# Steps of 12, 10 and 10 pairs instead of 8 in an attention kernel for recommendation

## The diff under test

A layer of a tile is now done in six steps of 12, 10, 10, 12, 10 and 10 pairs (468 or 390 columns), 18 steps a tile and 288 in all. The score regions in PSUM stand 171 apart instead of 256 where a half of a step has six pairs. The transposes of the probabilities go through a permuted identity (closed_up), so that each leaves its 78 wanted columns together and six fit in a bank. The embedding transposes, up to two in a step, go to X0 at the start of the step; the product into X1 runs first, and the one into X0 waits until ScalarE has copied them out. ScalarE does the ReLU of the last layer too, and the multiply by the linear weights follows on VectorE out of SBUF. The exponential stands between the two copies of the head products. Probabilities have one buffer instead of two, values two instead of three, the halves of x four instead of five; the transposed embeddings are a ring of 28 chunks. Dense chunks come one or two to a step over 15 steps, and the second dense layer in one step. Gathers of one to three fields are in every step, those with shuffles too.

```diff
-    UP = 8
-    C = UP * F
-    UL = NP // UP
+    PAIRS = [12, 10, 10, 12, 10, 10]
+    FIRST_PAIR = [0] + list(itertools.accumulate(PAIRS))[:-1]
+    G = max(PAIRS)
+    C = G * F
+    UL = len(PAIRS)
...
-    VS = 3
-    PS = 2
-    XS = 5
+    SP = 171
+    VS = 2
+    XS = 4
...
+    CHUNKS_AT = [1, 1, 1, 2, 1, 1, 2, 1, 1, 2, 1, 1, 2, 1, 1]
...
-    NEXT = 17
-    FIELDS_AT = [2, 2, 2, 2, 3, 2, 2, 2, 0, 2, 0, 2, 0, 2, 2, 0, 2, 2, 2, 0, 2, 2, 2, 2]
-    FIRST_FIELDS_AT = 3 * [4] + 5 * [3] + [0, 2, 0, 2, 2, 0, 2, 2, 2]
-    SHUFFLE_AT = {8: 0, 10: 1, 12: 2, 15: 3, 19: 4}
+    NEXT = 13
+    FIELDS_AT = [2, 3, 2, 3, 2, 3, 1, 3, 1, 3, 1, 2, 1, 2, 1, 3, 3, 3]
+    FIRST_FIELDS_AT = [5, 5, 4, 4, 4, 4, 1, 4, 1, 3, 1, 3]
+    SHUFFLE_AT = {6: 0, 8: 1, 10: 2, 12: 3, 14: 4}
...
+            for at, lo, n in ((0, 0, F), (F, 64, F), (HF, F, 64 - F)):
+                nc.gpsimd.tensor_copy(closed_up[:, at:at + n], ident[0:KR, lo:lo + n]).then_inc(pre_pool, 1)
...
-                for g in range(G // 2):
-                    last = nc.tensor.transpose(XB[j][0:KR, g * 128:g * 128 + KR],
-                                               pn[:, u % PS, j * (G // 2) + g, :, :].rearrange("q h f -> q (h f)")[:, 0:KR],
-                                               ident[0:KR, 0:KR])
+                for i in range(half(u, j)):
+                    last = nc.tensor.transpose(XB[1 - j][0:KR, i * HF:i * HF + KR],
+                                               pn[:, 6 * j + i, :, :].rearrange("q h f -> q (h f)")[:, 0:KR],
+                                               closed_up[:])
...
+                    at_least(pe, pt_ready, 2 * u)
+                    for k, n in enumerate(chunks):
+                        embedding(t, n, k)
                     pe.wait_ge(xl_ready, s + 1)
-                    for h in range(H):
-                        at_least(pe, pt_ready, 2 * (u - 1) + h + 1)
-                        product(XB[h][:, 0:C], layer_of(s), h * 128, s % XS).then_inc(y_ps, 1)
-                    dense(t, ts)
...
+                    product(XB[1], s, 128).then_inc(y_ps, 1)
+                    if chunks:
+                        pe.wait_ge(embT_ready, chunk_count(t, chunks[-1]))
+                    product(XB[0], s, 0).then_inc(y_ps, 1)
+                    dense(s)
+                if 0 < u < TOTAL:
+                    pe.wait_ge(x_new, u)
                 if 0 <= u < TOTAL:
...
+                    product(Ob, u, 256)
                     pe.wait_ge(pn_ready, u + 1)
                     for j in range(2):
                         pe.wait_ge(y_ready, min(2 * s + j + 1, 2 * TOTAL))
```

More of the change, by code:

```diff
@@ L36, in autoint @@
     ER = 10
+    RE = 28
     HF = H * F
-    FOLDS = (F - 1).bit_length()
     KR = 64 + F
@@ L53, in autoint @@
     STEPS = TOTAL + NEW_AT + 1
-    H1T_AT = FC - 1
-    L2_PARTS = [range(0, KC // 2)] + [range(c, c + 1) for c in range(KC // 2, KC)]
+    CHUNKS_AT = [1, 1, 1, 2, 1, 1, 2, 1, 1, 2, 1, 1, 2, 1, 1]
+    H1T_AT = len(CHUNKS_AT)
     L2_AT = H1T_AT + 1
@@ L76, in autoint, with chunk_steps @@
     FIRST_GATHERED = list(itertools.accumulate(FIRST_FIELDS_AT))
-    def chunk_steps(gathered, first, start):
+    def chunk_steps(gathered, first):
         steps = []
@@ L82, in chunk_steps, with embedded_at @@
             ready = first + next(i for i, done in enumerate(gathered) if done >= min(2 * n + 2, F)) + 1
-            steps.append(max(ready, steps[-1] + 1 if steps else start))
-        return steps
-    CHUNK_STEPS = chunk_steps(GATHERED, -LAG, -3)
-    FIRST_CHUNK_STEPS = chunk_steps(FIRST_GATHERED, 0, 0)
-    def chunk_at(s):
+            if n > 0:
+                ready = max(ready, steps[-1])
+            if n > 1 and steps[-2] == ready:
+                ready += 1
+            steps.append(ready)
+        return steps
+    CHUNK_STEPS = chunk_steps(GATHERED, -LAG)
+    FIRST_CHUNK_STEPS = chunk_steps(FIRST_GATHERED, 0)
+    def embedded_at(s):
         if s in FIRST_CHUNK_STEPS:
-            return 1, FIRST_CHUNK_STEPS.index(s)
+            return 1, [n for n in range(FC) if FIRST_CHUNK_STEPS[n] == s]
         for t in (s // NU + 1, s // NU + 2):
@@ L95, in chunk_at @@
             if 1 < t < TILES and at in CHUNK_STEPS:
-                return t, CHUNK_STEPS.index(at)
-        return None
+                return t, [n for n in range(FC) if CHUNK_STEPS[n] == at]
+        return 1, []
     def fields_at(s):
@@ L105, in fields_at, with dense_chunks @@
         return (t, range(GATHERED[i] - n, GATHERED[i])) if 1 < t < TILES else (t, range(0))
+    def dense_chunks(s):
+        t, ts = s // NU, s % NU
+        if s == -1 or ts == NU - 1:
+            return (t + 1, [0]) if t + 1 < TILES else (t, [])
+        if t < TILES and ts < len(CHUNKS_AT):
+            done = 1 + sum(CHUNKS_AT[:ts])
+            return t, list(range(done, done + CHUNKS_AT[ts]))
+        return t, []
     ctx = ExitStack()
@@ L131, in autoint @@
         b3_b = sb("b3_b", [128, 1])
-        wl_in = sb("wl_in", [F, 2, D])
         wl = sb("wl", [128, F])
@@ L235, in autoint, with pairs_of, half, regions @@
         block = ctx.enter_context(nc.Block())
-        def regions(j):
-            return slice(j * (G // 2), (j + 1) * (G // 2))
+        def pairs_of(u):
+            return PAIRS[u % UL]
+        def half(u, j):
+            return 6 if j == 0 else pairs_of(u) - 6
+        def regions(u, j):
+            return slice(6 * j, 6 * j + half(u, j))
+        def region_at(u, j, e, r):
+            if half(u, j) == 6:
+                return SP * (6 * j + 3 * e + r)
+            return 1024 + 512 * e + 256 * r
+        def region_step(u, j):
+            return SP if half(u, j) == 6 else 256
+        def sv_scores(u, j):
+            at, step = region_at(u, j, 0, 0), region_step(u, j)
+            return bass.AP(tensor=svt.tensor, offset=svt.offset + at, ap=[list(svt.ap[0]), [step, half(u, j)], [F, H], [1, F]])
+        def sv_values(u, j):
+            at, step = region_at(u, j, 0, 0) + HF, region_step(u, j)
+            return bass.AP(tensor=svt.tensor, offset=svt.offset + at, ap=[list(svt.ap[0]), [DH, H], [step, half(u, j)], [1, DH]])
         def landed(eng, t, f):
@@ L270, in converted_at @@
         def converted_at(s):
-            t, n = tile_step(s + CONVERT_AHEAD + 1)
-            return (t, n) if n < FC and t < TILES else None
+            return dense_chunks(s + CONVERT_AHEAD)
         def chunk_embedded(eng, t, n):
@@ L381, in _ @@
                     gather(fields_at(s)[0], f)
-                shuffle_at = SHUFFLE_AT if t else FIRST_SHUFFLE_AT
-                if ts in shuffle_at and t + 1 < TILES:
-                    for back in range(min(4, s + 1)):
+                if ts in SHUFFLE_AT and t + 1 < TILES:
+                    for back in range(min(3, s + 1)):
                         for f in fields_at(s - back)[1]:
                             landed(pool, fields_at(s - back)[0], f)
-                    shuffle_for(t + 1, shuffle_at[ts])
+                    shuffle_for(t + 1, SHUFFLE_AT[ts])
         @block.tensor
         def _(pe):
-            pe.wait_ge(pre_pool, 5)
+            pe.wait_ge(pre_pool, 8)
             pe.wait_ge(ld_w, LD_W)
@@ L417, in first_embedding, with embedding @@
                 last.then_inc(first_tr_ps, 1)
-            def embedding(t, n, alone):
+            def embedding(t, n, k):
                 w = LASTW if n == FC - 1 else 128
@@ L424, in embedding @@
                     landed(pe, t, f)
-                at_least(pe, embT_ready, chunk_count(t, n) - 1)
-                nc.tensor.matmul(Ob[0:w, EAT:EAT + TB], emb[:, n % ER, 0:w], ident[:], start=alone, stop=True,
-                                 is_transpose=True, skip_group_check=True).then_inc(tr_ps, 1)
+                nc.tensor.transpose(XB[0][0:w, k * TB:(k + 1) * TB], emb[:, n % ER, 0:w], ident[:]).then_inc(tr_ps, 1)
             def first_layer(t, n):
@@ L436, in first_layer, with dense @@
                 nc.tensor.matmul(Mb[:], c_hi[:, i % CR, :], w1_lo[:, n, :], start=False, stop=False)
[L437 to L445, removed]
+                nc.tensor.matmul(Mb[:], c_hi[:, i % CR, :], w1_hi[:, n, :], start=False,
+                                 stop=(n == FC - 1)).then_inc(chunk_used, 1)
+            def dense(s):
+                t, chunks = dense_chunks(s)
+                for n in chunks:
+                    first_layer(t, n)
+                t, ts = tile_step(s)
+                if ts == H1T_AT:
                     pe.wait_ge(h1_ready, t + 1)
@@ L449, in dense, with product @@
                     last.then_inc(h1T_ps, 1)
-                elif s <= L2_LAST:
+                elif ts == L2_AT:
                     pe.wait_ge(h1T_ready, t + 1)
-                    for c in L2_PARTS[s - L2_AT]:
+                    for c in range(KC):
                         last = nc.tensor.matmul(Mb[:, 0:N2], h1T[:, c, :], w2[:, c, :], start=(c == 0), stop=(c == KC - 1))
[L454 to L462, removed]
+                    last.then_inc(l2_ps, 1)
```

(149 more changed lines are left out.)

78 lines of the change are left out of this document (36 added, 42 removed).

## The computation

```python
embed_x = emb_table[X + offsets[None, :]]             # (2048, 39, 64)
att = embed_x
for i in range(3):                                    # _mhsa, 2 heads of 32
    q, k, v = (x @ Wq), (x @ Wk), (x @ Wv)            # reshaped to (B, n, 2, 32)
    scores = jnp.einsum('bihd,bjhd->bhij', q, k)
    attn = jax.nn.softmax(scores, axis=-1)
    out = jnp.einsum('bhij,bjhd->bihd', attn, v).reshape(B, n, D)
    att = jax.nn.relu(out + x @ Wr)
att_output = jax.nn.relu(att.reshape(B, FLAT) @ Wlin)
h = jax.nn.relu(embed_x.reshape(B, FLAT) @ W1 + b1)   # 2496 -> 512
h = jax.nn.relu(h @ W2 + b2)                          # 512 -> 256
dnn_output = jax.nn.relu(h @ W3 + b3)
return jax.nn.sigmoid(att_output + dnn_output)
```

## Baseline

| | before |
|---|---|
| time, median of 3 | 1950.44 us (1948.74 to 1951.15) |
| span of the profiled execution | 1948.6 us |
| TensorE matmul, busy | 1880.9 us, 97% |
| TensorE weight load, busy | 1663.1 us, 85% |
| VectorE, busy | 1688.9 us, 87% |
| ScalarE, busy | 1358.1 us, 70% |
| GpSimd, busy | 899.0 us, 46% |
| the chain that ended last | TensorE 92%, VectorE 3%, GpSimd 2%, issue 2%, ScalarE 1% |

### Profiler output for the unedited kernel

One profiled execution on the slowest core, in us unless ns is written; L12 is line 12 of the kernel. 1 busy time (PEld: TensorE's weight loads), 2 busy tenths in 40 slices (PEclk: granted clock), 3 DMA queues, 4 the chain that ended last, 5 costly groups with the idle time before them and its releaser, 6 DMA issues.

```text
span 1948.6 us, 105327 instructions
## 1 busy us (share of the span) xinstructions
PE 1880.9 (97%) x44960; PEld 1663.1 (85%) x44960; DVE 1688.9 (87%) x3771; ACT 1358.1 (70%) x3993; POOL 899.0 (46%) x949
## 2 busy tenths in 40 slices
PE   1799999999999999999999999999999999999998
PEld 0688888888888888888888888888888888888887
DVE  5688889898898989889898898989989898898987
ACT  2576777767777776777767777677777767677675
POOL 7654454545445454554545445454454545444000
PEclk9999999999999999999999999999999999999998
DMA  5111111111111111111111111111111111110000
GB/s 159 32 31 31 31 29 34 28 33 30 31 33 28 34 28 32 31 30 34 28 32 30 31 32 28 34 28 32 32 30 34 29 33 30 30 33 25 20 21 17
DMA packets 67862, 64.73 MB, mean 33 GB/s; under 512 B 24056, under 2 KB 54792, under 8 KB 67400
## 3 DMA queue, kind: packets, MB, share of 16 engines
q1 hardware_dynamic: 47432, 37.52, 6.6%
q0 software_dynamic: 19968, 20.49, 5.5%
HBM read 27.24 MB, written 0.01 MB: 14 GB/s over the span
## 4 chain that ended last, share of the span: by engine, by line
PE 92%; DVE 3%; POOL 2%; issue 2%; ACT 1%; DMA 0%; ACTq 0%; POOLq 0%
PE SV L481 21%; PE Ob L498 14%; PE X L467 14%; PE X L460 9%; PE X L462 5%; PE X L461 5%; PE Mb L435 4%; PE Mb L436 4%; PE Mb L437 4%; PE Ob L460 3%; PE Ob L462 3%; PE Ob L461 3%; POOL emb L356 2%; PE Ob L426 2%; PE Mb L453 1%
## 5 line engine op out<-in xcount | busy, mean ns | idle before, releaser
L356 POOL DMA_INDIRECT emb<-L_rec_emb_table,idx_t x624 | 662.6, 1062 | 665.1 <-PE Ob L498 479.9
L751 DVE TENSOR_REDUCE den<-sd 103x16 f32<-103x624 f32 x384 | 308.2, 803 | 186.2 <-ACT sd L624 181.5
L481 PE MATMUL SV<-yv,xs 64*39 64x142 f32 x12288 | 453.5, 285 | 2.5 <-ACT v_sb L627 1.4
L481 PEld LDWEIGHTS SV<-yv,xs 64*39 64x39 f32 x12288 | 344.2, 112 | 54.8 <-issue 28.1
L467 PE MATMUL X<-ident,pn 103*103 103x103 f32 x3072 | 343.3, 254 | 2.5 <-ACT yv L618 2.1
L608 ACT ACTIVATE xs<-Ob 128x312 f32<-128x312 f32 x256 | 110.6, 432 | 329.6 <-PE Ob L498 329.6
L498 PEld LDWEIGHTS Ob<-pt,v_sb 39*32 39x32 f32 x12288 | 265.2, 106 | 85.1 <-issue 84.0
L467 PEld LDWEIGHTS X<-ident,pn 103*103 103x103 f32 x3072 | 321.8, 171 | 18.4 <-issue 8.9
L731 DVE TENSOR_REDUCE mx<-SV 103x8 f32<-103x312 f32 x768 | 332.4, 474 | 5.3 <-PE SV L481 5.3
L736 DVE TENSOR_TENSOR sd<-SV,mx 103x312 f32<-103x312 f32 x768 | 331.2, 473 | 0.1
L333 POOL COPY xs<-embT 64x256 f32<-64x256 f32 x300 | 229.2, 764 | 213.9 <-PE Ob L498 93.9
(11 more groups left out here) (81 smaller groups left out, 2752.2 us busy)
## 6 DMA issues: line engine op xcount, KB each, us to landing
v_x<-v_sb SPq DMA_DIRECT2D x768, 39.0 KB
emb<-L_rec_emb_table,idx_t POOLq DMA_INDIRECT x624, 2.5
xs<-L_rec_W SPq DMA_DIRECT2D x19, 256.0 KB, 3.5
w<-L_rec_W SPq DMA_DIRECT2D x1, 512.0 KB
idx_in<-r_X SPq DMA_DIRECT2D x1, 312.0 KB, 4.0
b_b<-L_rec_b SPq DMA_DIRECT2D x1, 256.0 KB
b_b<-L_rec_b SPq DMA_DIRECT2D x1, 128.0 KB
w_b<-L_rec_W SPq DMA_DIRECT2D x1, 128.0 KB
```

Source lines behind the costliest of these rows:

```text
L356: nc.gpsimd.indirect_dma_start(out=emb[:, n % ER, f % 2 * D:(f % 2 + 1) * D], out_offset=None, in_=table, in_offset=bass.IndirectOffsetOnA ...
L481: last = nc.tensor.matmul(SV[64 * b:64 * b + F, at:at + YR], x_pair(u, e, p), yv[64 * e:64 * e + D, l, p, :], start=True, stop=True, skip_ ...
L751: nc.vector.tensor_reduce(den[:], pe_sb[:], AX.X, ALU.add).then_inc(den_ready, 1)
```

## On the chip

The kernel now needs 1.3% more time.

| | before | after |
|---|---|---|
| time, median | 1949.66 us (4 runs, 1948.74 to 1951.15) | 1976.72 us (4 runs, 1966.10 to 1982.11) |
| ratio to before | | 1.0127, 95% interval 1.0088 to 1.0166 |
| span of the profiled execution | 1948.6 us | 1976.6 us |
| TensorE matmul busy | 1880.9 us (97%) | 1859.0 us (94%) |
| VectorE / ScalarE busy | 1688.9 / 1358.1 us | 1613.4 / 1345.1 us |

The account below looks back on a forecast made before the run. TensorE was taken to set the pace, busy 97% of the span with 92% of the chain of waits. The sum was 1950 - 38 + 3 + 1 = 1916 us, range 1888 to 1950 in 8 of 10 cases.

Parts of the forecast that it names:

- six steps fewer per tile save about 0.4 us each, 38 us: TensorE: 384 steps become 288; product ramps and idle weight loads vanish 96 times at 0.4 us, saving 38 us.
- 3 us for filling and draining: Pipeline ends: about three steps, each a quarter to a half longer and partly empty, give 3 us back.
- the new waits inside a step cost 1 to 2 us over the run: TensorE waits for ScalarE to empty X0, mostly hidden behind one product into X1; 1 to 2 us allowed.
- nothing else on TensorE would change: TensorE: all product columns, transposes, score and output matmuls and dense chunks stay in both kernels; only per-step costs go.
- the strongest way to a slower kernel: Single buffers and ScalarE's copies stall TensorE 0.35 us in each of 288 steps, 101 us; near 2015 us; slower 0.14.

## Afterwards

### Why the prediction was wrong

The main cause of the measured outcome: TensorE waits for gathers that have not landed. A gather is the DMA that fetches embedding rows, and TensorE then transposes each chunk of them. Before, a chunk was transposed in the middle of a step, in the typical case 15 us after its last gather was issued; the change put the transposes at the head of the very next step, and the distance became 3 to 7 us for most chunks, with up to three gathers of 1.24 us each in the step ahead and a landing some 3 us after issue. In 26 steps TensorE stood idle for 26.6 us in all. The granted clock also dropped to 1.2 GHz in seven stretches, 27.3 us together against none before: four of them (17.1 us) with a gather wait, three (10.2 us) after a break in the supply of TensorE's instructions (third point). With the transposes one step later and nothing else altered, the kernel took 1940.6 us instead of 1976.7, no wait for a gather was left, and the time at the lower clock was 3.4 us. The 26.6 us of idle time and, as an estimate, half of the 23.9 us at the lower clock that went (12 us) make 38.6 us; the span fell by 38.0 us.

Point by point:

- That six steps fewer per tile save about 0.4 us each, 38 us, less 3 us for filling and draining: about right in size, in part by luck. The spans grew by 28.0 us; the later transposes give back 38.0 us of span (1976.6 - 1938.6), and the breaks at instruction blocks are 32.7 - 6.6 = 26.1 us more than before; 28.0 - 38.0 - 26.1 leaves -36 us. Reckoned from the run with later transposes it is 1938.6 - 1948.6 - (35.7 - 6.6) = -39 us. This is a remainder, not measured alone. It came in part from other places than I said: compared over twelve tiles, the products into X did not get cheaper (23.4 us per tile before, 23.6 with the later transposes), as the one into X0 now has a ramp of its own; the product into Ob (11.3 to 10.5), the scores (26.6 to 25.7) and the embedding transposes (2.7 to 1.9) did, the last of which is no per-step cost; the transposes of the probabilities became dearer (18.6 to 19.1), which I had not counted.
- That the new waits inside a step cost 1 to 2 us over the run: this is the step that failed. I looked only at ScalarE's copy, which the embedding transposes, now at the head of the step, have behind them, and not at the gather that they have in front. The copy's wait was 14.7 us of idle weight loads in 49 pieces, more than I allowed, though most of the copy is hidden by the second head's product (into X1), which stands between the transposes and the product that needs the copy: in the run that moved this product away, the transposes and the next product lay apart by 143 us in twelve tiles. Moving the transposes away from their gathers gave back 38.0 us of span, the clock included. The diff had shown the shorter distance, and the page of the kernel before the price of a gather, 1062 ns on GpSimd and 2.5 us to landing:

```profile
L356 POOL DMA_INDIRECT emb<-L_rec_emb_table,idx_t x624 | 662.6, 1062 | 665.1 <-PE Ob L498 479.9
...
emb<-L_rec_emb_table,idx_t POOLq DMA_INDIRECT x624, 2.5
```

- That nothing else on TensorE would change: a second miss. In a step of 12 pairs, 96 output matmuls, each with its weight load, run in about 1 us behind 48 score matmuls, and TensorE's instructions arrive too late: it stops at the edges of blocks of 256 instructions, 34 times for 32.7 us in all against 7 times for 6.6 us before. With half of the output matmuls left out there was none, with the same waits for gathers. Putting the embedding transposes and a wide product ahead of the output matmuls, on top of the later transposes, did not help (38 breaks and 26.5 us, against 38 and 35.7 us without, and by the ratios to the kernel before about 9 us slower in all).
- That the strongest way to a slower kernel was a chain through single buffers and ScalarE's copies, at 2015 us: it did not happen. In the waits of the changed kernel no row has TensorE wait for the probabilities. 17 pauses of 0.25 to 0.42 us (6.5 us) near the middle of the output matmuls may be waits for their copies, which the profile doesn't name. The range, 1888 to 1950 us, had left out a loss of some 64 us on TensorE: 38.0 us that went with the later transposes, and 26.1 us of breaks.

### What to carry to other kernels

When a change moves a consumer of a DMA ahead within a step, write down for it the distance from issue to use, before and after, beside the slowest landing: the engine that issues may have idle time (GpSimd 46% busy here) and still be late for one use. Undo such a thing by moving the use, not by removing the transfer; here one number gave back 36 us. And where an engine runs many very short instructions, look at long "issue" pieces in the middle of a group: count whether they fall at a fixed number of instructions.

### What the runs showed of the hardware

- TensorE's instructions come in blocks of 256, and it can stop at the edge of one: the breaks fell at instruction 256 k + 450, and those inside the output matmuls ended 2.2 to 2.9 us after the start of the 16,384-byte transfer k. With those outside the output matmuls there were 7 in the kernel before, 34 in the changed one and 38 in that with later transposes. I had not expected this cost in a kernel without branches.
- A transfer of TensorE's instructions beside a gather goes with a later landing: with such a transfer beside it a gather of the changed kernel took 2.67 us from its start to its last packet (median of 125), without one 2.14 us (median of 460), and 18 of the 26 gathers that TensorE waited for had one beside them.
- Two small matmuls on separate parts of the array cost hardly more than one: with one head's output matmuls left out, their phase fell from 20.0 us per tile, or the 18.0 of the kernel before, which has no breaks there, to 16.8 us, though half of the 1536 were gone.
- A gather instruction on GpSimd mostly takes 0.95 us, and at times up to 2.6 us; in the kernel before 54 of 624 took over 1.5 us, in the changed one 164. The mean rose from 1062 to 1240 ns. What stretches them was not tried.
